# A fused attention and FFN kernel: layer 1 in a new order, and squares summed by ScalarE

**Profile.** How to read it: one execution, slowest core, us unless ns; L and a number is a source line. 1 busy time by engine, 2 the same in 40 slices (tenths; PEclk the granted TensorE clock), 3 DMA queues, 4 the chain that set the end, 5 groups by cost and what they waited for, 6 DMA issues and landing times.

```text
span 602.9 us, 11637 instructions
## 1 busy us (share of the span) xinstructions
PE 559.8 (93%) x3729; PEld 412.3 (68%) x3729; DVE 492.6 (82%) x1018; ACT 464.5 (77%) x953; POOL 145.0 (24%) x218
## 2 busy tenths in 40 slices
PE   3655999999999999999999999999999999999994
PEld 2334686867768686877868686776868687686772
DVE  5984886979799797979889797979979797987664
ACT  4565788796969788796978879796977969697773
POOL 5522112213212221312312231231132132110100
PEclk9986999999999999999999999999999999999998
DMA  8000000000000000000000000000000000000000
GB/s 277 1 20 3 1 17 3 18 18 18 20 0 17 17 17 17 17 17 17 0 17 17 17 17 17 17 17 0 17 17 17 17 17 17 1 1 18 6 14 35
DMA packets 7368, 12.36 MB, mean 21 GB/s; under 512 B 817, under 2 KB 1841, under 8 KB 7345
## 3 DMA queue, kind: packets, MB, share of 16 engines
q1 hardware_dynamic: 7056, 11.93, 5.8%
q10 hardware_dynamic: 288, 0.13, 0.1%
HBM read 7.86 MB, written 4.19 MB: 20 GB/s over the span
## 4 chain that ended last, share of the span: by engine, by line
PE 64%; ACT 15%; issue 12%; DVE 7%; DMA 1%; SPq 0%; DVEq 0%; POOLq 0%; POOL 0%; ACTq 0%
PE fps L416 20%; PE fps L417 19%; ACT phiT L630 5%; PE ring L395 5%; PE ring L387 5%; PE ring L319 4%; PE ring L342 3%; ACT hid_hi L673 3%; PE ring L403 2%; ACT fps L674 2%; PE ring L326 2%; ACT wide L679 2%; DMA h<-in_h 1%; PE fps L459 1%; ACT x1T_hi L639 1%
## 5 line engine op out<-in xcount | busy, mean ns | idle before, releaser
L416 PE MATMUL fps<-hid_hi,w_hi 128*128 128x512 f32 x576 | 226.8, 394 | 2.4 <-DVE hid_lo L897 1.8
L417 PE MATMUL fps<-hid_lo,w_hi 128*128 128x512 f32 x576 | 226.4, 393 | 0.0
L416 PEld LDWEIGHTS fps<-hid_hi,w_hi 128*128 128x128 f32 x576 | 108.2, 188 | 26.8 <-DVE hid_lo L897 4.1
L673 ACT ACTIVATE hid_hi<-fps,col 128x512 fp32r<-128x512 f32 x128 | 88.2, 689 | 46.3 <-PE fps L417 46.0
L417 PEld LDWEIGHTS fps<-hid_lo,w_hi 128*128 128x128 f32 x576 | 108.3, 188 | 22.4
L897 DVE TENSOR_TENSOR hid_lo<-fps,hid_hi 128x512 fp32r<-128x512 f32 x128 | 87.0, 689 | 24.2 <-ACT fps L674 22.0
L630 ACT ACTIVATE phiT<-ring 128x512 f32<-128x512 f32 x128 | 73.6, 595 | 28.2 <-PE ring L342 28.2
L674 ACT ACTIVATE fps<-fps,col 128x512 f32<-128x512 f32 x128 | 84.4, 660 | 0.0
L883 DVE SCALAR_TENSOR_TENSOR h<-fps,col,gate_zo 128x512 f32<-128x512 f32 x64 | 47.9, 749 | 42.8 <-ACT gate_zo L660 41.4
L259 DVE TENSOR_TENSOR phi_k<-phi_k 128x896 f32<-128x896 f32 x64 | 70.0, 1098 | 1.8 <-ACT v_one L602 1.3
L342 PE MATMUL ring<-qT,sel 128*128 128x512 f32 x128 | 55.3, 442 | 13.6 <-issue 9.0
(11 more groups left out here) (107 smaller groups left out, 939.3 us busy)
## 6 DMA issues: line engine op xcount, KB each, us to landing
x_b<-in_x SPq DMA_DIRECT2D x16, 256.0 KB, 2.5
out<-gate_zo SPq DMA_DIRECT2D x16, 256.0 KB, 2.0
h<-in_h SPq DMA_DIRECT2D x1, 1024.0 KB, 8.1
gate_zo<-in_h SPq DMA_DIRECT2D x1, 1024.0 KB, 10.7
wide<-in_w SPq DMA_DIRECT2D x3, 256.0 KB, 3.9
sel_raw<-in_sel SPq DMA_DIRECT2D x1, 384.0 KB, 8.5
w_qkv_raw<-in_w_kv SPq DMA_DIRECT2D x1, 128.0 KB, 2.7
const<-in_consts ACTq DMA_DIRECT2D x1, 115.0 KB, 3.0
```

The costliest lines, as they stand in the source:

```text
L416: nc.tensor.matmul(fps[:, bank, :], w_hi[:, o:o + P], hi, start=start, stop=False)
L417: mm = nc.tensor.matmul(fps[:, bank, :], w_hi[:, o:o + P], lo, start=False, stop=stop and not with_lo)
L673: nc.scalar.activation(hid[1 - layer][0][:, m, :], fps[:, bank, :], ACT.Gelu, scale=scale)
```

**Old kernel.**

- median of 3 runs: 604.39 us (604.31 to 605.26)
- profiled execution: 604.67 us, span 602.9 us
- TensorE matmul (PE): 559.8 us busy, 93%
- VectorE (DVE): 492.6 us, 82%
- ScalarE (ACT): 464.5 us, 77%
- GpSimd (POOL): 145.0 us, 24%
- chain that ended last: PE 64%, ACT 15%, issue 12%, DVE 7%
- granted TensorE clock, mean: 0.984

**Reference program.**

```python
normed = gamma * x / max(norm(x), 1e-12) * sqrt(128)        # norm: root of the sum of squares
q, k, v = heads(normed @ w_q) / 4, heads(normed @ w_kv)       # 8 heads of 16
q, k = taylor(q), taylor(k)                                 # [1, x, outer(x, x) * sqrt(0.5)]
state, k_sum = einsum('bhnd,bhne->bhde', k, v), sum(k, axis=2)
att = einsum('bhnd,bhde->bhne', q, state) / max(einsum('bhnd,bhd->bhn', q, k_sum), 1e-5)
x = layernorm(x + merge(att) @ w_out)
h = silu((x @ w1.T) * s1) * ((x @ w2.T) * s2)
h = gelu((h @ h1.T) * hs1)
h = gelu((h @ h2.T) * hs2)
out = layernorm(x + (h @ w3.T) * s3)
```

**Modification.** TensorE now does two pairs of layer 1, then the transposes of the state, the rest and x, then the other two pairs, then both apply passes and the transposes of y, and then the first two projections. RING follows. ScalarE does the last two square sums (7, then 6) in the next step, between its first two SiLUs, and no longer ahead of its copy of y. ScalarE squares x in four activations of 128 columns, each with its own sum; VectorE's reduction of 512 columns goes. VectorE takes `x_lo` ahead of the first `gate_lo`, and the first `phi_k_main` behind the first GELU tile.

```diff
 RING = (
-    ("stateT", MIDDLE, 0), ("restT", MIDDLE, 1), ("xT", FRONT, 2), ("kv0", FRONT, 3), ("acc0", MIDDLE, 0),
-    ("acc1", MIDDLE, 1), ("kv1", FRONT, 2), ("kv2", FRONT, 3), ("out", MIDDLE, 0), ("qT", FRONT, 1), ("kv3", FRONT, 2),
+    ("stateT", MIDDLE, 0), ("restT", MIDDLE, 1), ("xT", FRONT, 2), ("acc0", MIDDLE, 0), ("acc1", MIDDLE, 1),
+    ("kv0", FRONT, 3), ("kv1", FRONT, 2), ("kv2", FRONT, 3), ("out", MIDDLE, 0), ("qT", FRONT, 1), ("kv3", FRONT, 2),
...
                     if ffn:
                         layer1(t, 0, with_lo)
+                        layer1(t, 1, with_lo)
                     if middle:
                         transpose_state(t)
-                    if ffn:
-                        layer1(t, 1, with_lo)
-                    if middle:
                         transpose_rest(t)
                     if front:
                         transpose_x(t)
                     if ffn:
                         layer1(t, 2, with_lo)
+                        layer1(t, 3, with_lo)
                     if middle:
                         apply_main(t)
-                    if ffn:
-                        layer1(t, 3, with_lo)
-                    if front:
-                        project_kv(t, 0)
-                    if middle:
                         apply_rest(t)
                     if tail:
                         transpose_y(t)
                     if front:
+                        project_kv(t, 0)
                         project_kv(t, 1)
...
                 act.wait_ge(x_loaded[par], 8 * (t + 2 - par))
                 if is_positive(t):
-                    act.wait_ge(ss_ready, t)
-                nc.scalar.activation(sq[:, :, :], x_b[par][:, :, :], ACT.Square).then_inc(sq_ready, 1)
+                    act.wait_ge(ssc_ready, t)
+                for j in range(NT):
+                    op = nc.scalar.activation(sq[:, j, :], x_b[par][:, j, :], ACT.Square, accum_out=ss[:, j:j + 1])
+                op.then_inc(ss_ready, 1)
...
                 if ffn:
                     silu(t, 0)
                 if middle:
-                    ring_copy(t, "stateT", w_main[:, :], ring[:, bank_of(RING, "stateT"), 0:2 * P], half_c)
+                    square_sums(t - 1, 7, 6)
                 if ffn:
                     silu(t, 1)
                 if middle:
+                    ring_copy(t, "stateT", w_main[:, :], ring[:, bank_of(RING, "stateT"), 0:2 * P], half_c)
                     ring_copy(t, "restT", w_rest[:, :], ring[:, bank_of(RING, "restT"), 0:2 * P])
...
                     gate_hi(t, 2)
+                    gate_hi(t, 3)
                 if front:
                     copy_kv(t, 0)
-                if ffn:
-                    gate_hi(t, 3)
-                if front:
                     copy_kv(t, 1)
...
                     ring_copy(t, "state", st[:, :, :].rearrange("p g f -> p (g f)"),
                               ring[:, bank_of(RING, "state"), 0:2 * FEAT])
-                    square_sums(t, 6, 7)
                 if ffn:
                     copy_y(t)
...
             def sum_squares(t):
-                dve.wait_ge(sq_ready, t + 1)
-                nc.vector.tensor_reduce(ss[:, :], sq[:, :, :], AX.X, ALU.add).then_inc(ss_ready, 1)
                 dve.wait_ge(ss_ready, t + 1)
...
                     gate_mult(t, 0)
                     gate_mult(t, 1)
+                if front:
+                    x_lo(t)
+                if ffn:
                     gate_lo(t, 0)
-                if front:
-                    x_lo(t)
-                if ffn:
                     gate_mult(t, 2)
...
-                if front:
-                    phi_k_main(t, 0)
                 if middle:
                     normalise(t)
                 if tail:
                     sum_z(t, 1 - par)
                 if ffn:
                     gelu_tile(t, 0, 0)
+                if front:
+                    phi_k_main(t, 0)
+                if ffn:
                     gelu_tile(t, 0, 1)
```

More of the change, by code:

```diff
@@ L190, in build @@
             sem(n) for n in ("lo_sums_ready", "lo_max_ready", "lo_max_T", "lo_max1_ready"))
-        sq_ready, ss_ready, ssc_ready, rn_ready, xn_ready = (
-            sem(n) for n in ("sq_ready", "ss_ready", "ssc_ready", "rn_ready", "xn_ready"))
+        ss_ready, ssc_ready, rn_ready, xn_ready = (
+            sem(n) for n in ("ss_ready", "ssc_ready", "rn_ready", "xn_ready"))
         x_hi_ready, q_hi_ready, q_lo_ready = sem("x_hi_ready"), sem("q_hi_ready"), sem("q_lo_ready")
@@ L557, in second_step @@
                 apply_main(1)
+                apply_rest(1)
                 project_kv(1, 0)
-                apply_rest(1)
                 project_kv(1, 1)
@@ L904, in step @@
                     gate_mult(t, 1)
-                    gate_lo(t, 0)
                 if front:
@@ L908, in step @@
                 if ffn:
+                    gate_lo(t, 0)
                     gate_mult(t, 2)
```

**Forecast.** TensorE bounds the steady state and ScalarE fixes its wait for the copy of y; 0.1 + 0.3 - 0.2 gives 0.2 us a step, 2.5 us over fourteen full steps: 606.9 us, 8 times in 10 between 598.5 and 612.

**Outcome.** Change in run time: -0.41%.

| | before | changed |
|---|---|---|
| median | 604.52 us (20 runs, 603.34 to 605.48) | 602.22 us (20 runs, 599.57 to 604.48) |
| profiled execution, span | 604.67 us, 602.9 us | 602.43 us, 600.5 us |
| PE busy | 559.8 us, 93% | 561.7 us, 94% |
| DVE busy | 492.6 us, 82% | 475.4 us, 79% |
| ACT busy | 464.5 us, 77% | 474.8 us, 79% |

The changed kernel takes 0.9959 of the time of the kernel before, with a 95% interval of 0.9948 to 0.9969: 2.3 us faster, where 606.9 us had been forecast.

A forecast was written before the change was run, and what follows sets the result against it.

The forecast's parts named there:

- changeovers: TensorE, apply passes and layer-1 pairs kept together: about two changeovers saved, estimated at 0.2 us a step.
- ScalarE's queue moves back by about 1.1 us: ScalarE's squares of x: four activations with reads take 1.6 to 1.9 us with little overlap, against 0.66 us for one.
- the prediction's own sum: One step: copy of y 0.1 later, transposes 0.3, changeovers -0.2, in all 0.2 us longer.
- The prediction's other side: ScalarE's queue moves only 0.5 us, TensorE's stall vanishes, 0.6 us a step gained, 596 us; faster by over 0.2%: 0.32.
- A stall of 0.5 us at the last square sum: TensorE at the last square sum: the queue's 1.1 us delay uses up the slack and stalls it about 0.5 us.
- The transposes of the state: TensorE: the state's transposes, 0.3 us, now come after the copy of y and add to the step.
- the 0.53 us of slack: ScalarE's fifth square sum ends 0.53 us before the start of the TensorE matmul that needs its bank.
- the removed sum of 0.68 us: VectorE loses a 0.68 us sum, but waited for ScalarE right after it, so that saves nothing.

**Why the prediction was wrong.**

The kernel became 2.3 us faster, ratio 0.9959, where 2.5 us slower had been forecast, because two opposite effects of 8 us and more nearly cancel. The new order alone, with x squared by one activation as before, takes 593.77 us, 11 us less than the kernel before. The short squares alone, in the old order, take 612.82 us, 8 us more. In the changed kernel they take back 8.4 us of the 11. The prediction had both effects, at about the right places, and put too high a price on the second.

In a repeated step of 34.61 us, by the distance between TensorE's starts, the new order saves 0.89 us (to 33.72 us): about 0.65 us for the wait at layer 1, for the bank that ScalarE's copy of y empties, and about 0.25 us for fewer changeovers. The short squares add 0.62 us to that (to 34.35 us).

- **What bounds the kernel.** It said that TensorE is the limit and that ScalarE, though less busy, fixes its only regular wait, the one for the copy of y. Right: moving two square sums from ahead of that copy into the next step, and nothing else, gave 598.62 us, 6.2 us less. Putting them back in the changed kernel gave 614.03 us.
- **The failed step: "ScalarE's queue moves back by about 1.1 us", for four short squares in place of one long.** It added up durations of activations and accumulator reads, "with little overlap". Measured, an activation and its read take 0.29 us from start to start, since each read runs under its activation's end and the next activation starts under the read. The block took 1.33 us against 0.69 us, a delay of 0.64 us. The durations themselves had been taken too short, 0.29 and 0.195 us for 0.34 and 0.23 us; the overlap, put near nothing, was the error: added up, the measured durations are 2.27 us. With 0.64 in place of 1.1 us the prediction's own sum, 0.1 - 0.46 + 0.3 - 0.2, gives -0.26 us a step, which is what was measured; that it fits so exactly is luck, as the two moved sums and the transposes were each a little smaller than put. The prediction's other side assumed a delay of 0.5 us, so the truth lay nearer to it.
- **What followed from it.** A stall of 0.5 us at the last square sum was forecast; it was 0.24 us, half of it waiting and half the slow restart. The copy of y was to start 0.1 us later; with 0.64 us of delay and the two sums, which held the place for 0.96 us, gone, it starts 0.32 us earlier in ScalarE's own sequence. The transposes of the state, put at 0.3 us, took 0.23 us from ahead of the matmul that waits (0.14 us, and 0.09 us for the slower start behind them). TensorE still waits for the copy, 0.22 us instead of 0.59 us by the distance between starts (0.43 us in the list of waits). The parts nearly add up: 0.59 - 0.32 + 0.23 - 0.24 = 0.26 us.
- **The other side's price.** It said that with a delay of 0.5 us the stall would vanish and the whole 0.6 us a step be gained. No run has that delay, but it looks too much: the 0.53 us of slack was the distance to one matmul only. With the new order and the old squares the copy of y ends just 0.20 us ahead of its matmul, and there a delay of 0.64 us lengthens a step by 0.62 us, nearly all of it.
- **Changeovers.** Put at 0.2 us a step. The two apply passes take 3.58 us together, from first start to what follows them, and 3.72 us apart; the two kv projections 0.81 instead of 0.90 us. That is 0.23 us, right. Keeping the layer-1 pairs together saved nothing that the rows show: up to the transposes of x the new order with the old squares and the old order with the two sums moved take the same time. From there on the first is 0.46 us a step shorter: 0.23 us for apply passes and projections, and about 0.2 us for a wait that the second has ahead of its first apply pass, for ScalarE's copy of the rest of the state. The Trainium skill, "TensorEngine Tiling (Array Packing)", Key Properties, says that changing the tiling mode drains TensorE. The trace is in line with it, with 0.34 instead of 0.23 us to the next start behind the 32-column tiles, but does not single it out: the same 0.34 us follow a plain wait, and 0.31 us follow the transposes of x.
- **Sum and place.** A step was to be 0.2 us longer; it was 0.26 us shorter. (Fourteen times 0.2 us are 2.8 us, not the 2.5 us of the forecast; that is of no account here.)
- **What was left out.** The prediction took the peeled steps as unchanged. The start came 1.4 us later: behind the second apply pass, the first kv projection reached VectorE 2.0 us later, and the attention output waited behind its products in VectorE's program. With these two swapped in the second step alone the kernel took 599.52 us, 2.7 us less; about 0.5 us of that came by way of the granted clock, which from 56 to 60 us was then 1.00 instead of 0.62. The short squares have a part in it too: with the long square put back the steady part began 1.8 us earlier.
- **VectorE.** It said that the removed sum of 0.68 us saves nothing, as VectorE waited for ScalarE right after it. Nothing speaks against it: with that sum put back, and the long square with it, the kernel was 8.4 us faster. No run takes the sum away alone.

**What to carry to other kernels.**

When an engine with 77% busy time holds one buffer that the busiest engine needs, the order of its queue at that point is worth more than its load: one move of 1 us of work out of the way of that buffer gained 6 us here. A delay in such a queue reaches every buffer behind it, so look for the smallest slack of them all, not for the first. For a block of short instructions take the distance from start to start, not the sum of durations, and check the peeled first steps when a repeated order changes, for a wait there can sit in another engine's program.

**What was not expected of the hardware.**

- A square of 128 columns with its accumulator read holds ScalarE for 0.29 us, though the rows read 0.34 and 0.23 us. Four of them hold it twice as long as one square of 512 columns (1.33 against 0.69 us). The Trainium skill, "ScalarE: Activation LUTs", What ACT_TABLE_LOAD costs, says that back-to-back activations overlap by about 93 ns. The trace about agrees for plain ones: the copy of y starts at 473.45 and lasts 0.68 us, and its follower starts at 474.02, an overlap of 0.11 us. Between a square and its accumulator read, and between the read and the next square, the overlap is larger, 0.14 us: the read starts 0.20 us behind its activation and the next activation 0.09 us behind the read.
- A matmul that had to wait, even for 0.1 us, is followed by its successor after 0.34 us, not 0.23: a short stall costs 0.1 us on top.
- TensorE's granted clock is given as 0.50 from 18 to 28 us in the changed kernel (the 1.2 GHz level), and as 1.00 in the kernel before. The matmuls say otherwise: near 20.5 us two matmuls of 512 columns start 0.43 us apart in the changed kernel and 0.42 us apart in the kernel before, against 0.23 us in the steady steps. So both ran at the lower level there, and the mean clocks of the two kernels, 0.975 and 0.984, cannot be compared to the last digit. For the first 30 us trust the distance between starts.
